# Per-token matmuls of a state-space kernel split over two column groups, and their turn into rows in the transpose form

## The diff under test

A matmul now takes two tokens or one instead of three. For each token index there are two column groups: the weights of groups 0 and 1 (64 columns, outputs on partitions 0 to 63) against W of groups 0 and 1, and the weights of group 2 (32 columns, outputs on partitions 64 to 95) against W of groups 1 and 2; the second block of each such pair, or the own one, is what the turn reads (DIAGONAL). With the two halves t that is four tiles in turn. A product takes 32 columns instead of 48, so 16 tokens fill a PSUM bank: four copies of 512 columns replace eight of 480 and 96. The units of W become 8, 8, 10 and 6 tokens. The turns get PSUM tensors of their own, and those whose output begins at partition 0 (groups 0 and 2) use the transpose form.

```diff
-        IDX = 64
-        KT = sb("ssm_kt", [GROUPS * STEP, IDX, GROUPS, BLOCKS])
-        UNITS = ((0, 10), (10, 20), (20, 30), (30, 32))
-        psK = [[ctx.enter_context(nc.psum_tensor(f"psK{t}{b}", [P, 512], F32)) for b in range(len(UNITS))] for t in range(2)]
-        products = lambda t, b: psK[t][b][0:GROUPS * STEP, 0:(UNITS[b][1] - UNITS[b][0]) * GROUPS * BLOCKS].rearrange("p (r j c) -> p r j c", j=GROUPS, c=BLOCKS)
-        psX = [[psK[t][b][:, 0:BLOCKS // 2 * STEP].rearrange("p (c a) -> p c a", a=STEP) for t in range(2)] for b in range(2)]
+        IDX, ROWS = 64, HALF
+        KT = sb("ssm_kt", [GROUPS * STEP, IDX, 2, BLOCKS])
+        UNITS = ((0, 8), (8, 16), (16, 26), (26, 32))
+        psK = [[ctx.enter_context(nc.psum_tensor(f"psK{t}{b}", [P, ROWS, 2, BLOCKS], F32)) for b in range(2)] for t in range(2)]
+        psX = [[ctx.enter_context(nc.psum_tensor(f"psXK{b}{t}", [P, BLOCKS // 2, STEP], F32)) for t in range(2)] for b in range(2)]
+
+        COLUMNS = (((0, 1), (0, 1)), ((2,), (1, 2)))
+        DIAGONAL = (0, 1, 1)
...
-        BY_ACT = ((0, 0), (1, 0), (0, 1), (1, 1), (0, 2), (0, 3))
-        BY_DVE = ((1, 2), (1, 3))
+        BY_ACT, BY_DVE = ((0, 0), (1, 0), (0, 1)), ((1, 1),)
...
             pe.wait_ge(s_v, 3 + GROUPS)
-            for b, (r0, r1) in enumerate(UNITS):
-                pe.wait_ge(s_w, 3 * (b + 1))
-                for r in range(r0, r1):
+            for n, (r0, r1) in enumerate(UNITS):
+                pe.wait_ge(s_w, 3 * (n + 1))
+                for row in range(r0, r1):
+                    b, r = divmod(row, ROWS)
                     for part in range(2):
-                        for t in range(2):
-                            rows = slice(t * NS, (t + 1) * NS)
-                            mm = nc.tensor.matmul(products(t, b)[:, r - r0], V[rows, part, :, :, r].rearrange("p j e -> p (j e)"),
-                                                  W[rows, part, :, r::STEP].rearrange("p c j -> p j c"), start=(part == 0), stop=(part == 1))
-                            if r == r1 - 1 and part == 1:
-                                mm.then_inc(s_kmm, 1)
+                        for own, read in COLUMNS:
+                            for t in range(2):
+                                rows, out = slice(t * NS, (t + 1) * NS), slice(own[0] * STEP, (own[-1] + 1) * STEP)
+                                mm = nc.tensor.matmul(psK[t][b][out, r], V[rows, part, own[0]:own[-1] + 1, :, row].rearrange("p j e -> p (j e)"),
+                                                      W[rows, part].rearrange("p c (j r) -> p j c r", j=GROUPS)[:, read[0]:read[-1] + 1, :, row],
+                                                      start=(part == 0), stop=(part == 1))
+                                if r == ROWS - 1 and part == 1 and own == COLUMNS[-1][0]:
+                                    mm.then_inc(s_kmm, 1)
...
-                        mm = nc.tensor.matmul(psX[half][tile][p0:p0 + IDX, c % (BLOCKS // 2), :], KT[rows, :, j, e],
-                                              consts[rows, ORDER + j * STEP:ORDER + (j + 1) * STEP], start=True, stop=True)
+                        to, of, by = psX[half][tile][p0:p0 + IDX, c % (BLOCKS // 2), :], KT[rows, :, DIAGONAL[j], e], consts[rows, ORDER + j * STEP:ORDER + (j + 1) * STEP]
+                        mm = nc.tensor.matmul(to, of, by, start=True, stop=True) if p0 else nc.tensor.transpose(to, of, by)
                 mm.then_inc(s_kturn, 1)
```

More of the change, by code:

```diff
@@ L184, in state_space @@
         sine_table = sb("sine_table", [P, 1])
-        BY_ACT = ((0, 0), (1, 0), (0, 1), (1, 1), (0, 2), (0, 3))
-        BY_DVE = ((1, 2), (1, 3))
+        BY_ACT, BY_DVE = ((0, 0), (1, 0), (0, 1)), ((1, 1),)
         block = ctx.enter_context(nc.Block())
         def rows_in(t, b):
-            r0, r1 = UNITS[b]
-            return KT[:, t * STEP + r0:t * STEP + r1], products(t, b)
+            return KT[:, t * STEP + b * ROWS:t * STEP + (b + 1) * ROWS], psK[t][b][0:GROUPS * STEP]
         def tokens_out(half, tile):
@@ L493, in _ @@
                         rows, (tile, p0) = slice(j * STEP, (j + 1) * STEP), divmod(j * IDX, P)
-                        mm = nc.tensor.matmul(psX[half][tile][p0:p0 + IDX, c % (BLOCKS // 2), :], KT[rows, :, j, e],
-                                              consts[rows, ORDER + j * STEP:ORDER + (j + 1) * STEP], start=True, stop=True)
+                        to, of, by = psX[half][tile][p0:p0 + IDX, c % (BLOCKS // 2), :], KT[rows, :, DIAGONAL[j], e], consts[rows, ORDER + j * STEP:ORDER + (j + 1) * STEP]
+                        mm = nc.tensor.matmul(to, of, by, start=True, stop=True) if p0 else nc.tensor.transpose(to, of, by)
                 mm.then_inc(s_kturn, 1)
             for _ in range(CLOCK):
-                nc.tensor.matmul(psK[0][3][:, 0:256], consts[:, 0:P], consts[:, 0:256], start=True, stop=True)
+                nc.tensor.matmul(psK[0][0].rearrange("p r j c -> p (r j c)")[:, 0:256], consts[:, 0:P], consts[:, 0:256], start=True, stop=True)
 class Heads:
```

## The program it belongs to

```python
def tok(log_dt, B_ri, inv_A_real, A_imag, C_ri, L):       # C_ri is the input x of this core: [192, 64, 2]
    dt = exp(log_dt)
    A = -exp(inv_A_real) + 1j * A_imag                     # [192, 64]
    dtA = A * dt[:, None]
    C = (B * C) * (exp(dtA) - 1.0) / A
    V = exp(dtA[:, :, None] * arange(512))                 # [192, 64, 512]
    return 2.0 * einsum('hn,hnl->hl', C, V).real           # [192, 512]
h = concatenate([tok(...), txt], axis=1)
h = h + attention(layernorm(h)); h = h + ffn(layernorm(h))
```

## Baseline

| | before |
|---|---|
| device time, median of 3 runs (lowest to highest) | 194.14 us (193.87 to 194.25) |
| device time of the profiled execution | 194.07 us |
| its span, slowest core (fastest core) | 192.5 us (181.6 us) |
| mean granted TensorE clock, slowest core (fastest core) | 0.87 (0.981) |
| TensorE matmuls busy | 145.4 us, 76% |
| VectorE busy | 121.0 us, 63% |
| ScalarE busy | 112.0 us, 58% |
| per-token matmuls, L481 | 256 records, 22.0 us busy |
| granted clock, 34.8 to 66.0 us | 1.00 |
| granted clock, 71 to 81, 86 to 96, 96 to 130 us | 0.85, 0.60, 0.81 |

### Its profile

The page is one execution under the profiler, slowest core; times in us unless marked ns, Lnnn a source line. Parts: engine busy times, 40 slices in busy tenths (PEclk is TensorE's granted clock), DMA queues, the critical chain, the costliest instruction groups (busy, mean ns, idle before and its releaser), DMA issues. The chain is left out here.

```text
span 192.5 us, 3212 instructions; the slowest of 8 cores (181.6 to 192.5 us)
## 1 busy us (share of the span) xinstructions
PE 145.4 (76%) x1161; PEld 93.1 (48%) x1164; DVE 121.0 (63%) x270; ACT 112.0 (58%) x253; POOL 32.8 (17%) x109
## 2 busy tenths in 40 slices
PE   0000000799999889975989999989999899999992
PEld 0000000799988746763456455554534244445661
DVE  2999999950013547652898559685345877997511
ACT  4999991020211169764946478784866545987330
POOL 1000000000000500000121101110000158997800
PEclk9999999999999998886588888888888888888887
DMA  6899980000000599873903333335730000000102
GB/s 117 255 304 291 250 191 9 0 3 0 3 0 3 126 239 300 308 153 83 192 13 113 119 104 113 111 109 170 231 94 3 0 0 0 0 0 2 54 3 82
DMA packets 7743, 19.97 MB, mean 104 GB/s; under 512 B 880, under 2 KB 3888, under 8 KB 7248
## 3 DMA queue, kind: packets, MB, share of 16 engines
q1 hardware_dynamic: 6576, 15.58, 30.4%
q10 hardware_dynamic: 1152, 4.19, 7.3%
HBM read 18.25 MB, written 1.47 MB: 102 GB/s over the span
## 5 line engine op out<-in xcount | busy, mean ns | idle before, releaser
L481 PE MATMUL psK<-ssm_w,ssm_v 64*96 64x48 f32 x256 | 22.0, 358 | 34.8 <-DVE ssm_w L458 34.8
L481 PEld LDWEIGHTS psK<-ssm_w,ssm_v 64*96 64x96 f32 x256 | 21.8, 260 | 34.8 <-issue 34.8
L986 DVE TENSOR_REDUCE mx<-psP 128x2 f32<-128x512 f32 (+2 forms) x40 | 23.5, 606 | 13.3 <-PE psP L810 7.4
L953 ACT ACTIVATE prob<-psS 128x512 f32<-128x512 f32 x32 | 18.8, 601 | 11.6 <-PE psS L840 11.4
L1089 ACT ACTIVATE w_signs<-w_stage 128x1024 bf16<-128x1024 f32 x16 | 16.8, 1050 | 7.9 <-PEq L554 3.5
L1095 ACT ACTIVATE w_stage<-w_stage 128x1024 f32<-128x1024 f32 x16 | 16.9, 1059 | 0.3
L271 ACT COPY ssm_kt<-psK 96x480 f32<-96x480 f32 (+1 forms) x6 | 2.8, 502 | 24.4 <-PE psK L481 24.4
L709 PE MATMUL psP<-sb_wo,att 128*128 128x512 f32 (+1 forms) x32 | 14.1, 712 | 0.0
L1053 POOL CAST mh<-mx 128x8 bf16<-128x8 f32 x8 | 1.5, 189 | 56.1 <-DVE mx L986 56.1
L837 PE MATMUL psS<-heads_q,heads_k 128*128 128x320 bf16 x32 | 10.8, 338 | 0.0
L628 POOL MEMSET ln_power<- 128x3 f32 x1 | 0.1, 100 | 62.0 <-POOLq L144 62.0
(11 more groups left out here) (213 smaller groups left out, 331.2 us busy)
## 6 DMA issues: line engine op xcount, KB each, us to landing
w_stage<-in_w SPq DMA_DIRECT2D x8, 512.0 KB, 10.6
w_stage<-in_w ACTq DMA_DIRECT2D x8, 512.0 KB, 3.8
heads_q<-in_padding SPq DMA_DIRECT2D x1, 1920.0 KB, 23.3
sb_wq<-in_wq SPq DMA_DIRECT2D x1, 1024.0 KB, 9.3
sb_wo<-in_wo SPq DMA_DIRECT2D x1, 1024.0 KB, 16.3
b_rows<-in_b SPq DMA_DIRECT2D x1, 1024.0 KB, 6.6
rope<-in_rope SPq DMA_DIRECT2D x1, 640.0 KB, 7.8
q_rows<-rope_parts SPq DMA_DIRECT2D x4, 160.0 KB, 3.3
```

The source lines that it names most:

```text
L481: mm = nc.tensor.matmul(products(t, b)[:, r - r0], V[rows, part, :, :, r].rearrange("p j e -> p (j e)"), W[rows, part, :, r::STEP].rearran ...
L953: nc.scalar.activation(prob[:, (g // 2) % 2, i % (2 * GQ), :], o[:, :], ACT.Exp, scale=DK ** -0.5).then_inc(s_exp, 1)
L986: done(nc.vector.tensor_reduce(to, of, AX.X, ALU.max, negate=True), n)
```

## Measured

The edit cost 12.4% of the run time.

The changed kernel takes 218.09 us (median of 4 runs, 217.47 to 218.51) against 194.00 us of the kernel before beside it: 1.124 times as long, 95% interval 1.120 to 1.127. The profiled execution after took 217.47 us, with a span of 215.9 us on its slowest core; before it was 194.07 us and 192.5 us.

The account below looks back on a forecast made before the run. TensorE was taken to bound the changed stage, with VectorE pacing only its start. The terms -2.0 - 1.3 - 0.5 + 0.4 sum to -3.4 us; with some possibly lost to a lower clock, the forecast was 191.0 us, range 189.0 to 196.0.

Parts of the forecast that it names:

- an earlier start: Start of the per-token matmuls: the first unit of tables has 8 rows for 10, so its 2.6 us shrink by 0.5.
- longer last copies: Copies after the per-token matmuls: the last grow from 96 to 512 columns, 0.25 to about 0.7 us, giving 0.4 back.
- the term for the products: Per-token matmuls on TensorE: 512 records at 39 ns each take 20 us, 2 us less than 22.
- The term for the turns: Turns into rows on TensorE: 64 records for 96 and transposes streaming once take 1.3 us off their 3.7.
- the strongest way to the other side: Per-token matmuls: overlap no better, or waits at each width switch; 24 to 27 us, kernel near 196 us; slower 0.32.
- the matmuls of before run serially: Per-token matmuls before: weight load and stream look serial, 96 + 2x48 columns at 2.4 GHz being 80 ns against 86 measured.
- what follows shifts with the stage: Everything after the turns starts later and should shift with the stage; some could be lost to the lower granted clock.

## Afterwards

### Why the prediction was wrong

The prediction was 191.0 us, faster; the kernel took 218.09 us. It summed -2.0 us for the per-token matmuls (the products), -1.3 for the turns into rows, -0.5 for an earlier start and +0.4 for longer last copies. The first two terms failed, with +18.83 and +5.24 us measured. A record, in what follows, is one entry of the profile; an fp32 matmul shows as two.

**The main cause: TensorE changes the shape of its tile 127 times in the products, and each change costs 0.139 us.** The change takes a pair of tokens (64 weight columns) and a single one (32 columns) in alternation. In the round of them that was read closely, at 50 us, the trace shows at each change a stretch of 0.06 to 0.07 us with no new weight load while the matmuls already begun come to their end; over the stage the loads are idle for 8.1 us, and the rest of the loss is most likely overlap between matmuls that such a stretch breaks off, which no row shows by itself. The products went from 21.98 to 40.81 us. With the same matmuls sorted by width, 7 changes instead of 127, the products took 24.17 us and the kernel 201.06 us (16.64 us less over 120 changes is the 0.139 us); with the second column group also made 64 columns wide, so that no width changes, they took 19.15 us and the kernel 195.91 us. The Trainium skill, page "TensorEngine Tiling (Array Packing)", section Tiling Modes, states that changing the tiling mode, not just the tile, drains TensorE. The trace agrees, as far as the widths of the weights tell the mode; the page gives no price, which here is the 0.139 us.

**The second cause: the turns alternate between transposes and plain matmuls.** The prediction took 1.3 us off the turns because 64 records replaced 96 and a transpose streams once. They went from 3.74 to 8.98 us instead. Put into the kernel before as its only change, the transpose form gave 8.98 us there too and 198.97 us for the kernel. With the transposes sorted ahead of the plain matmuls the turns took 5.06 us: 32 transposes in 1.2 us, so the form itself is fast. The saving of 3.92 us over the 29 changes of form that went away is 0.135 us for each, a lower bound, since sorting also left the plain ones alone in one tile. The Trainium skill, on that same page, "TensorEngine Tiling (Array Packing)", section Tile-to-Partition Mapping, says that column tiling and the transpose mode for fp32 exclude each other, by which a plain matmul with column tiling and a transpose would need a change of mode; no run here shows which mode the transposes ran in.

**The step that failed** is, above all, the term for the products, "at the pace of the turns, 39 ns, it is 20 us". The pace itself was right: four tiles of one width in turn need 37 ns a record, 19.15 us. But the row of the turns it was taken from holds tiles of one shape only (32 rows by 64 columns, all plain matmuls), while the new products alternate between two shapes; with that the record took 80 ns. The term for the turns failed in the same way: it counted records (64 for 96) and put the going to and fro between transposes and plain matmuls at nothing. The prediction did name the wait at each change of width as the strongest way to the other side, but put it at 2 to 5 us, which over 127 changes is 16 to 39 ns each, a kernel of about 196 us, and gave a slower kernel 0.32. It worked out no price for one change and no number of changes. The trace of the kernel before held a hint that it did not read: in the attention stage matmuls of 64 weight columns (L818 of that kernel) stand between matmuls of 128, and their weight loads wait there, 13 times, for nothing that the profile shows (us in total, times, longest):

```profile
PEld psP L818 <- issue: 2.2, 13, 0.3
```

That is 0.17 us each time, near the price that a change of width had here. Other loads of that trace also wait like this, and no run shows that it is the same wait, so it is a hint and not a price; but it spoke for a wider bound.

**A reading that was very likely wrong, without hurting the sum:** that the matmuls of before run serially although two row tiles alternate. A record of 64 weight columns and 32 moving ones takes 118 ns where one tile is used alone, 62 ns with two tiles in turn (15.8 us for 256), 39 ns with three (the turns before, 3.74 us for 96) and 37 ns with four (19.15 us for 512). The larger record of before, with 96 and 48 columns, took 86 ns, less than the smaller one alone in its tile; so its two tiles most likely overlapped already, and the sum of weight and moving columns at 2.4 GHz fitted by chance (a lone tile with 96 columns was not run). The row it was confirmed on does not bear it out either: the heads' projection, 324 ns, ran at a granted clock of 0.85, where the same sum gives 376 ns, not 320.

**What was right:** the longer last copies (0.4 us forecast, 0.48 measured), and that what follows shifts with the stage: from the end of the turns to the end of the span it is 131.5 us before and 130.7 us after. The first unit of tables did shrink, by 0.42 us (0.5 forecast), and the products began 0.29 us earlier; but that start lay between 33.80 and 34.61 us in the runs with these units, so the 0.29 is within what runs differ by. With both alternations taken away, one width and plain matmuls only, the kernel ran in 191.09 us, against 193.90 us before. That it met the 191.0 us of the prediction is in part luck: the products gave 2.9 us where 2.0 were summed, the turns gave nothing where 1.3 were, and the start happened to be 1.0 us earlier.

### What to carry to other kernels

Before small matmuls are split over tiles, look whether consecutive ones keep the shape of the tile: keep one width, even if columns are computed for nothing (here 64 columns instead of 32 took 21.7 us off the products), or sort by width. The same held here for transposes mixed with plain matmuls: as plain matmuls throughout, the turns took 3.74 us with 96 records, mixed with transposes 8.98 us with 64. A pace read from a row is that of its own mix of shapes; where the new order has a transition that no row shows, it needs a term of its own, times the number of transitions.

### What the runs showed of the hardware

- A change between tiles of 64 and of 32 columns costs 0.139 us here, nearly four times the 37 ns that a matmul record takes with four tiles of one width.
- Tiles in turn overlap: with 64 weight and 32 moving columns a record takes 118, 62, 39 and 37 ns with one, two, three and four tiles, so the fourth brought almost nothing. The tiles have 32 rows in the first and third figure (the turns) and 64 in the others (the products), and what limits the pace was not tried.
- A fp32 transpose of a 32x64 block takes about 38 ns in a row of its kind, yet 32 of them among plain matmuls made the turns 5.24 us longer.
